# Peak and sum over partitions by TensorE in the context stage, with its tiles and the inner bias reordered

## What was changed

The peak is taken in three steps: TensorE turns the column of 128 row tops into a row, VectorE takes the maximum of the row, TensorE spreads it to all partitions with a product against a row of ones. The sum is one product of a matrix of ones with the column of sums. GpSimd keeps only the layer-norm steps of the four tiles. The sums of the mean move from bank 3, which they shared with `psH`, to bank 6; the mean and the inner bias get columns of bank 5. The inner bias moves from the attention stage to the context stage, and the common row two (VectorE) and three (TensorE) steps later in the attention's pipeline. The lists of VectorE, ScalarE and TensorE for the four tiles are reordered. The names of semaphores are left out here.

```diff
@@ -1228,7 +1228,7 @@
         psNew = ps[:, 5]
-        psSim, psRow, psBias = ps[:, 5, 0:K], ps[:, 5, P:P + K], ps[:, 5, 2 * P:2 * P + DC]
+        psSim, psRow = ps[:, 5, 0:K], ps[:, 5, P:P + K]
         psP = ps[:, 3:5, 0:H * (DK + 1) // 2].rearrange("p r (c n k) -> p r c n k", c=DC, n=2)
@@ -1382,11 +1382,6 @@
                 nc.vector.tensor_copy(parts[last], crow[last]).then_inc(late.crow_part, 1)
-            def inner_bias():
-                dve.wait_ge(late.bias_psum, DC)
-                nc.vector.tensor_tensor(late.inner_bias[:], psBias, late.attn_bias[:], ALU.add).then_inc(late.bias_ready, 1)
@@ -1535,7 +1530,7 @@
                              (6, low_new), (5, residual), (3, remember(1)), (1, once(context_weights)),
-                             (3, once(common_row)), (5, once(inner_bias)), (10, each(low_inner))])
+                             (5, once(common_row)), (10, each(low_inner))])
@@ -1686,7 +1681,7 @@
                 if t == 0:
-                    pe.wait_ge(late.bias_ready, 1)
+                    pe.wait_ge(late.crow_ready, 1)
                 freed(pe, sim_top, t, back=1)
@@ -1711,16 +1706,6 @@
                 mm.then_inc(late.crow_psum, 1)
-            def inner_bias():
-                pe.wait_ge(late.crow_ready, 1)
-                pe.wait_ge(late.inner_in, 16)
-                for j in range(DC):
-                    for c in range(DC):
-                        mm = nc.tensor.matmul(psBias[:, j:j + 1], late.raw_inner[:, c, j * P:(j + 1) * P],
-                                              late.norm[:, 1, c:c + 1], start=c == 0, stop=c == DC - 1)
-                    mm.then_inc(late.bias_psum, 1)
@@ -1828,8 +1813,7 @@
-            run_stages(pe, [(2, once(common_row)), (4, once(inner_bias)),
-                            (3, turn_sk), (3, read_memory(0)), (5, turn_a), (2, queries), (4, turn_probs), (3, sum_update(0)),
+            run_stages(pe, [(5, once(common_row)), (3, turn_sk), (3, read_memory(0)), (5, turn_a), (2, queries), (4, turn_probs), (3, sum_update(0)),
                             (1, turn_xn), (2, keys), (7, similarity), (4, attend), (3, read_memory(1)), (2, values),
@@ -1904,8 +1888,9 @@
         ps = ph.banks()
-        psT, psS, psH, psP, psM = (lambda p: ps[:, p]), ps[:, 2, 0:K], ps[:, 3], ps[0:K, 7, 0:P], ps[:, 3]
-        psC = ps[:, 3, 0:DC]
+        psT, psS, psH, psP, psM = (lambda p: ps[:, p]), ps[:, 2, 0:K], ps[:, 3], ps[0:K, 7, 0:P], ps[:, 6]
+        psTops, psPeak, psSum = ps[0:1, 5, 0:P], ps[:, 5, P:P + 1], ps[:, 5, P + 1:P + 2]
+        psC, psBias = ps[:, 5, P + 2:P + 2 + DC], ps[:, 5, P + 8:P + 8 + DC]
@@ -1996,16 +1981,6 @@
-            def peak():
-                pool.wait_ge(peak_ready, 1)
-                nc.gpsimd.partition_all_reduce(col[:, 1:2], col[:, 0:1], P, bass.bass_isa.ReduceOp.max).then_inc(peak_known, 1)
-            def sum_weights():
-                pool.wait_ge(w_ready, 1)
-                nc.gpsimd.partition_all_reduce(col[:, 4:5], col[:, 3:4], P, bass.bass_isa.ReduceOp.add).then_inc(sum_known, 1)
             def whole_xn(k, p):
@@ -2035,12 +2010,7 @@
             pool.wait_ge(one_made, 1)
-            peak()
-            layernorm_scale(0, 0)
-            layernorm_scale(1, 1)
-            sum_weights()
-            layernorm_scale(2, 0)
-            layernorm_scale(3, 1)
+            run_stages(pool, [(0, layernorm_scale)], OWN)
             run_stages(pool, [(0, whole_xn), (0, add_bias)], OWN)
@@ -2079,15 +2049,20 @@
+            def top_of_all():
+                dve.wait_ge(tops_turned, 1)
+                nc.vector.tensor_reduce(col[0:1, 1:2], psTops, AX_X, ALU.max, negate=True).then_inc(top_known, 1)
             def minus_peak():
-                dve.wait_ge(peak_known, 1)
-                nc.vector.tensor_scalar(col[:, 2:3], col[:, 1:2], -1.0, None, ALU.mult).then_inc(npeak_ready, 1)
+                dve.wait_ge(peak_spread, 1)
+                nc.vector.tensor_copy(col[:, 2:3], psPeak).then_inc(npeak_ready, 1)
...
                 dve.wait_ge(sum_known, 1)
-                nc.vector.reciprocal(col[:, 5:6], col[:, 4:5]).then_inc(rsum_ready, 1)
+                nc.vector.reciprocal(col[:, 5:6], psSum).then_inc(rsum_ready, 1)
@@ -2108,6 +2083,11 @@
                 nc.vector.tensor_tensor(wcl[:, c], wc[:, c % 2], wch[:, c], ALU.subtract).then_inc(wcl_ready, 1)
+            def inner_bias():
+                dve.wait_ge(late.bias_psum, DC)
+                nc.vector.tensor_tensor(late.inner_bias[:], psBias, late.attn_bias[:], ALU.add).then_inc(late.bias_ready, 1)
@@ -2189,15 +2169,14 @@
             peak()
             statistics(0, 0)
+            top_of_all()
             aggregate(0, 0)
             minus_peak()
-            statistics(1, 1)
-            aggregate(1, 1)
-            inverse_sum()
-            for k in (2, 3):
+            for k in range(1, OWN):
                 statistics(k, k % 2)
                 aggregate(k, k % 2)
             low_xn(0, 0)
+            inverse_sum()
             low_xn(1, 1)
             tops(0, 0)
             divide(0, 0)
@@ -2206,25 +2185,26 @@
             divide(1, 1)
             keep_means()
             low_xn(3, 1)
+            scaled_weights(0)
+            product(0, 0)
             tops(2, 0)
             divide(2, 0)
-            product(0, 0)
             low_z(0, 0)
+            scaled_weights(1)
+            product(1, 1)
             tops(3, 1)
             divide(3, 1)
-            product(1, 1)
+            inner_bias()
             low_z(1, 1)
-            scaled_weights(0)
-            scaled_weights(1)
+            low_scaled_weights(0)
             product(2, 0)
-            low_scaled_weights(0)
+            low_scaled_weights(1)
             low_z(2, 0)
+            scaled_weights(2)
             product(3, 1)
-            low_scaled_weights(1)
             low_z(3, 1)
-            scaled_weights(2)
+            low_scaled_weights(2)
             scaled_weights(3)
-            low_scaled_weights(2)
             low_scaled_weights(3)
             run_stages(dve, [(0, residual), (1, inner_normalise), (2, low_xs), (3, low_a)], OWN)
             dve.wait_ge(v_in, 48)
@@ -2332,32 +2312,32 @@
                 act.wait_ge(biased, e * TE + n + 1)
                 nc.scalar.activation(last[:, n % 2], last[:, n % 2], ACT.Gelu).then_inc(last_ready, 1)
+            mean_exponentials()
             normalise(0, 0)
-            mean_exponentials()
             normalise(1, 1)
             high_xn(0, 0)
             normalise(2, 0)
             high_xn(1, 1)
+            normalise(3, 1)
             keep_context()
-            normalise(3, 1)
-            keep_sums()
             exponentials(0, 0)
             high_xn(2, 0)
+            keep_sums()
             exponentials(1, 1)
             high_xn(3, 1)
             keep_pT(0, 0)
             exponentials(2, 0)
+            high_scaled_weights(0)
             keep_pT(1, 1)
             high_z(0, 0)
             exponentials(3, 1)
             keep_pT(2, 0)
+            high_scaled_weights(1)
             high_z(1, 1)
             keep_pT(3, 1)
-            high_scaled_weights(0)
-            high_scaled_weights(1)
             high_z(2, 0)
+            high_scaled_weights(2)
             high_z(3, 1)
-            high_scaled_weights(2)
             high_scaled_weights(3)
             for g in range(FIRST):
                 high_weights(g)
@@ -2417,9 +2397,29 @@
+            def turn_tops():
+                pe.wait_ge(peak_ready, 1)
+                nc.tensor.transpose(psTops, col[:, 0:1], ident[:]).then_inc(tops_turned, 1)
+            def spread_peak():
+                pe.wait_ge(top_known, 1)
+                nc.tensor.matmul(psPeak, ones[0:1], col[0:1, 1:2], start=True, stop=True).then_inc(peak_spread, 1)
+            def inner_bias():
+                pe.wait_ge(late.inner_in, 16)
+                for j in range(DC):
+                    for c in range(DC):
+                        mm = nc.tensor.matmul(psBias[:, j:j + 1], late.raw_inner[:, c, j * P:(j + 1) * P],
+                                              late.norm[:, 1, c:c + 1], start=c == 0, stop=c == DC - 1)
+                    mm.then_inc(late.bias_psum, 1)
             def weighted_sums():
...
                 pe.wait_ge(w_ready, 1)
+                nc.tensor.matmul(psSum, ones[:], col[:, 3:4], start=True, stop=True).then_inc(sum_known, 1)
                 for t in range(TB):
@@ -2444,7 +2444,6 @@
                 if k == 0:
                     pe.wait_ge(rows_in, 16)
-                    pe.wait_ge(hc_ready, 1)
                 reached(pe, pT_ready, k)
                 own_freed(pe, z_ready, k, back=1)
                 for c in range(DC):
@@ -2456,6 +2455,10 @@
                 if k == 0:
                     pe.wait_ge(late.cw_kept, 1)
+                if k == 1:
+                    pe.wait_ge(late.bias_ready, 1)
+                if k == 2:
+                    pe.wait_ge(sums_ready, 1)
                 if k == OWN - 1:
```

(22 more changed lines are left out.)

## The program it belongs to

```python
# x after the second layer's attention; ctx is 77 rows of 512
hc = layernorm(x)
Sim = (hc @ w1)[:, :, None] + (ctx @ w2)[:, None, :] + einsum('bid,bjd->bij', hc * w3, ctx) + b_sim
hq_hat = softmax(Sim, axis=2) @ ctx
Batt = softmax(max(Sim, axis=2), axis=1)               # over all 2048 tokens
hc_bar = einsum('bi,bid->bd', Batt, hc)[:, None, :]
x = x + concat([hc, hq_hat, hc * hq_hat, hc * hc_bar]) @ W_qv + b_qv
...
xn = layernorm(layernorm(x)) * ln_scale + ln_bias      # flat below is layernorm(x)
x_attn = xn @ attn_w.T + attn_b + flat                 # ln_bias @ attn_w.T + attn_b is the "inner bias"
x = x + gelu(expert_ffn(x_attn) @ next_w.T + next_b)
```

## Baseline

| | before |
|---|---|
| median of 3 runs | 1154.85 us |
| the profiled execution | 1155.03 us |
| span of its slowest core (core 6) | 1153.2 us |
| spans of the 8 cores | 1137.9 to 1153.2 us |
| TensorE busy on that core | 985.0 us (85%) |
| VectorE, ScalarE, GpSimd busy | 761.1, 648.8, 366.6 us |
| the context stage on core 6 starts | at 947.4 us |

### Its profile

The page is one execution under the profiler, slowest core; times in us unless marked ns, Lnnn a source line. Parts: engine busy times, 40 slices in busy tenths (PEclk is TensorE's granted clock), DMA queues, the critical chain, the costliest instruction groups (busy, mean ns, idle before and its releaser), DMA issues. The chain is left out here.

```text
span 1153.2 us, 24935 instructions; the slowest of 8 cores (1137.9 to 1153.2 us)
## 1 busy us (share of the span) xinstructions
PE 985.0 (85%) x9635; PEld 665.1 (58%) x9702; DVE 761.1 (66%) x1564; ACT 648.8 (56%) x1422; POOL 366.6 (32%) x637
## 2 busy tenths in 40 slices
PE   4999967899899759888869999999999753698997
PEld 2454425666666424444458787867777521468875
DVE  4435425589998546899536888888888731466653
ACT  3334327777667448989754676766666310327763
POOL 2433332122344036788510122232221211442000
PEclk9999987999999869999978999999999867799999
DMA  8402600000000060000020000100000004013651
GB/s 268 140 1 89 203 1 1 1 2 2 2 1 2 1 192 1 1 1 1 1 80 2 2 3 2 39 2 3 2 2 2 2 18 189 1 38 112 200 154 49
DMA packets 13454, 52.24 MB, mean 45 GB/s; under 512 B 2635, under 2 KB 2891, under 8 KB 10008
## 3 DMA queue, kind: packets, MB, share of 16 engines
q1 hardware_dynamic: 12904, 47.49, 12.6%
q10 hardware_dynamic: 432, 3.15, 0.9%
HBM read 49.58 MB, written 1.05 MB: 44 GB/s over the span
## 5 line engine op out<-in xcount | busy, mean ns | idle before, releaser
L643 ACT ACTIVATE x_probs<-x_banks,x_ntop 128x77 f32<-128x77 f32 x256 | 79.2, 334 | 22.5 <-DVE x_ntop L525 22.5
L1105 PE MATMUL f_banks<-store_first,f_qxT 128*128 128x512 bf16 x125 | 42.1, 420 | 24.4 <-ACT f_qxT L1041 24.2
L1115 PE MATMUL f_banks<-store_store,f_qhT 128*128 128x512 bf16 x248 | 57.3, 379 | 2.7 <-DVE all_x L1026 1.5
L990 DVE SCALAR_TENSOR_TENSOR f_hid<-f_banks,store_scale,f_b 128x512 f32<-128x512 f32 x64 | 45.3, 745 | 16.0 <-DMA f_b<-in_b_f 10.2
L2174 DVE TENSOR_TENSOR store_store<-store_store 128x1024 bf16<-128x1024 f32 x30 | 37.2, 1240 | 26.9 <-ACT store_store L2259 26.8
L643 ACT ACTIVATION_READ_ACCUMULATOR x_probs<-x_banks,x_ntop 128x1 f32 x256 | 55.0, 215 | 0.0
L1768 PE MATMUL a_banks<-a_xh,store_wh 128*128 128x128 bf16 x512 | 50.9, 223 | 1.8 <-ACT a_v L1620 1.8
L2520 PE MATMUL l_banks<-all_x,store_store 128*128 128x256 bf16 x384 | 47.2, 273 | 4.5 <-DVE all_x L2237 3.4
L1768 PE MATMUL a_banks<-a_xl,store_wh 128*128 128x128 bf16 x512 | 50.8, 223 | 0.0
L1768 PE MATMUL a_banks<-a_xh,store_wl 128*128 128x128 bf16 x512 | 50.6, 222 | 0.0
L346 PE MATMUL a_banks<-a_wh,a_xl 128*128 128x512 bf16 x191 | 49.9, 384 | 0.0
(11 more groups left out here) (397 smaller groups left out, 2941.9 us busy)
## 6 DMA issues: line engine op xcount, KB each, us to landing
store_store<-in_w_f SPq DMA_DIRECT2D x32, 512.0 KB, 4.4
store_store<-in_w_f SPq DMA_DIRECT2D x8, 1024.0 KB, 15.2
all_x<-in_x SPq DMA_DIRECT2D x16, 256.0 KB, 3.3
store_store<-in_w_x SPq DMA_DIRECT2D x4, 1024.0 KB, 8.1
store_store<-in_w_a ACTq DMA_DIRECT2D x3, 1024.0 KB, 11.3
store_store<-in_w_x0q SPq DMA_DIRECT2D x1, 1024.0 KB, 7.6
store_store<-in_w_x0k SPq DMA_DIRECT2D x1, 1024.0 KB, 10.1
store_store<-in_w_x0v SPq DMA_DIRECT2D x1, 1024.0 KB, 12.7
```

The costliest lines, as they stand in the source:

```text
L643: e = nc.scalar.activation(probs[:, p, h], psS(j)[:, n], ACT.Exp, bias=ntop[:, p, h:h + 1], accum_out=total[:, p, h:h + 1])
L990: nc.vector.scalar_tensor_tensor(out=hid[:, p, cols], in0=psH(n), scalar=ffn.scale[:, t:t + 1], in1=b1[:, cols], op0=ALU.mult, op1=ALU.add ...
L1105: mm = nc.tensor.matmul(psH(n), qxT[:, p, c, :], ffn.up(c)[:, n * D:(n + 1) * D], start=c == 0, stop=c == DC - 1)
L1115: mm = nc.tensor.matmul(psY, qhT[:, p, c, :], ffn.down(c), start=c == 0, stop=c == FC - 1)
```

## On the chip

Faster: a run takes 3.0% less time than it did.

The kernel takes 1120.73 us (median of 4 runs, 1119.75 to 1121.49) against 1154.85 us before; the ratio is 0.9704, 95% interval 0.9685 to 0.9723. The profiled execution of after has a span of 1118.2 us on its slowest core, now core 2; the eight cores lie between 1107.5 and 1118.2 us.

What follows compares the result with a forecast made beforehand. It took the kernel, where the change acts, to be bound by a wait, not arithmetic or transfers. 22.8 - 1 + 4 + 3 - 5 + 4 = 27.8 us back gave 1127 us, range 1118 to 1138 us.

Steps and rivals of the forecast that it cites:

- The gaps on GpSimd are the cost of the reductions themselves, not of the start of the stage.: Context stage, GpSimd's queue: gaps of 9.34 and 9.65 us around the first reduction were read as the reductions' own cost.
- The forecast's strongest rival: GpSimd's gaps belong to the stage's start; nothing comes back, inner bias adds 6 us, 1161 us; chance of slower 0.03.
- They give back 22.8 us, less 1 us for what replaces them.: Context stage: TensorE's waits of 16.4 and 6.4 us vanish; the replacing transposes and products cost 1 us.
- the two waits of the sum: TensorE's waits in the context stage: 16.41 us for a normalised tile, and 6.44 us more through the second reduction.
- 4 us for the order of the tiles and the separate bank, 3 us for the clock.: Context stage, TensorE: half of 8 idle us back by reordered products and the mean's own bank; 3 us for the clock.
- The inner bias costs 5 us in the context stage and returns 4 us in the attention.: Moving its 32 products from attention to context stage costs about 5 us there and returns perhaps 4 us in the attention.
- the first term: Context stage: 22.8 us back from TensorE's two waits, less 1 us for what replaces the reductions.
- what was given for everything else, 6 us: Context stage and attention: 4 us for idle time, 3 for the clock, less 5 for the inner bias, plus 4 returned.

## Afterwards

### Why the prediction was right, and where its sizes were off

The main cause of the measured gain of 34 us is that the two reductions over partitions are no longer done by GpSimd, where they stood ahead of the layer-norm steps of the tiles. With that alone, and the tiles, the bank and the inner bias as before, the kernel took 0.9737 of its time, about 30 us less, and the whole change brought 0.9704; the intervals overlap (0.9699 to 0.9774 and 0.9685 to 0.9723), so the rest of the change isn't shown to bring anything. The counter-test: one reduction whose result nobody reads, put back ahead of the layer-norm steps of the changed kernel, raised the ratio from 0.9704 to 0.9846, about 16 us, and TensorE again stood for 14.85 us before its first normalised tile. The same instruction behind GpSimd's last work on the four tiles cost nothing (0.9685, interval 0.9637 to 0.9733); between these two places of one instruction, on one chip, lie some 18 us.

That test is for one queue and one reduction. The second reduction also held VectorE, which stood for 17.54 us until it had the sum, with the statistics of the third and fourth tile behind it in its list. By these lists another order on GpSimd alone would not have freed the third tile. A kernel that keeps both reductions on GpSimd, behind the layer-norm steps, with VectorE's list to match, was not tried.

The forecast was 1127 us, 28 us down, and 1120.7 us came, within the range of 1118 to 1138 us. Step by step:

- **The gaps on GpSimd are the cost of the reductions themselves, not of the start of the stage.** Right; both tests above show it. The forecast's strongest rival, that nothing would come back, had this step wrong.
- **They give back 22.8 us, less 1 us for what replaces them.** Right in mechanism, too small: with the reductions alone the kernel gained about 30 us, and the stage up to the closing projection fell from 70.0 to 74.5 us to 43.2 to 43.5 us, 27 to 31 us by core. The sum was read on the core that ended last, whose stage took 70.2 us, one of the shortest of the eight: that core was last because it had begun the second attention last, at 581.4 us, and taken 366.0 us for it where six others took 359. The cores differ at least in part because the reductions do: GpSimd was silent for 16.2 to 23.1 us around the first and for 13.2 to 17.4 us around the second. And on the core of the sum 26.4 us came back before the second tile's similarity. Beside the two waits of the sum, one of 1.58 us for VectorE went, and the work between them ran faster, the weighted sums in 3.64 us instead of 5.15 us. The granted clock from the first tile's transposes to the third's was 0.71 on that core; with the reductions alone moved, the weighted sums had it at 1.00.
- **4 us for the order of the tiles and the separate bank, 3 us for the clock.** Not found again in the time. A gain by the clock came already with the step above. With the order and the bank added and the inner bias left in the attention, the stage took 37.9 to 40.9 us on four cores instead of 43.2 to 43.5 us, but the way from the closing projection to the end took 136.8 to 139.8 us on them instead of 135.7 to 135.8 us. The whole kernel took 0.9726 (0.9686 to 0.9766) against 0.9737 (0.9699 to 0.9774), which doesn't tell the two apart. What lengthens the end was not tried; the kernel before had 135.6 to 137.0 us there.
- **The inner bias costs 5 us in the context stage and returns 4 us in the attention.** Both were too small, and the balance was right. In the stage it takes 6.8 us (37.9 to 44.7 us on the shortest core of each kernel): its 32 products run at the lower clock there, with records of 352 ns instead of 250 ns, which overlap in time. The attention gets 6.4 us shorter on most cores (359.0 to 352.6 us) and about 10 us on the slowest (366.0 to 356.3 us). On a core of the first kind the inner bias was 3.73 us at full clock, and two waits went, 1.1 us ahead of it and 3.7 us ahead of the common row, while 1.4 us of a new one came; these come to 7.1 us, a little more than the 6.4. The move alone, on the kernel before, gave 0.9979 (0.9956 to 1.0003).

That the total came within 7 us of the forecast is in part luck: the first term was some 8 us too small (21.8 against about 30), and what was given for everything else, 6 us, stands against a remainder of about 4 us that the runs can't tell from nothing.

On the choice of engine, the Trainium skill, page GPSIMD Engine Reference, section "When to use GPSIMD", lists a cross-partition reduce among the things for which GpSimd is the only option. Here the measurement decides otherwise: for one column of 128 values, a transpose of 0.37 us, a reduction on VectorE of 0.26 us and a product with ones of 0.58 us did the peak, and a product of 0.28 us the sum, where on the core that ended last the reductions had held GpSimd for 19.4 us and 13.6 us between its neighbouring work.

The record of such an instruction isn't its price: 0.38 us for the reduction over partitions, with 8.5 and 11.1 us of silence around it, where a small layer-norm step beside it is recorded with 0.19 us and the next follows after 0.07 us (935.86 to 936.05 us, then 936.12 us, in the profile after the change).

### What to carry to other kernels

Read the idle time on both sides of a rare instruction, not its recorded length, and look at what stands behind it in its engine's queue: the small layer-norm steps had nothing to do with the peak and waited for it all the same. Look at the engine that reads its result as well: VectorE stood for 17.54 us with work behind it that had nothing to do with the sum. Here a reduction over partitions of one column was cheaper as a transpose, a reduction along the row and a product with ones. If it must stay on GpSimd, its place in the queue counts: one that nobody read cost about 16 us ahead of the layer-norm steps and nothing behind the tiles' last work; with a reader, this was not tried. When a sum is read from the slowest core, ask first in which stage that core is slow; where it isn't the stage of the change, the other cores' rows are the better base.

### What the runs showed of the hardware

- One reduction of 128 x 1 over partitions is recorded with 0.38 to 0.41 us. On the core that ended last GpSimd was silent for 9.34 and 9.65 us around the first (19.4 us with the record) and for 5.81 and 7.35 us around the second (13.6 us); on the other cores it was 16.2 to 23.1 us for the first and 13.2 to 17.4 us for the second. Around one that nobody read it was silent for 8.50 and 11.07 us. Why the lengths differ is open.
- TensorE ran 32 products of one column back to back, 6.90 us busy of 6.90 us, at a granted clock of 0.50, and with a median record of 352 ns on all eight cores. In the attention of the kernel before, the same 32 had 250 ns each and took 3.73 us, at full clock, on six of the eight cores, and had 352 ns on the two whose attention took 366 us. Where small work is moved to, it can cost nearly twice as much. In both kernels with the inner bias in the context stage whose windows were read, the clock had fallen before the 32 products began (0.71 ahead of them in one, 0.50 in the other).
